# The second head group's attention product, ahead of the scale row and the first product

**Profile.** The page is one execution under the profiler, slowest core; times in us unless marked ns, Lnnn a source line. Parts: engine busy times, 40 slices in busy tenths (PEclk is TensorE's granted clock), DMA queues, the critical chain, the costliest instruction groups (busy, mean ns, idle before and its releaser), DMA issues.

```text
span 388.2 us, 7718 instructions
## 1 busy us (share of the span) xinstructions
PE 294.2 (76%) x1997; PEld 250.4 (64%) x1997; DVE 343.0 (88%) x1719; ACT 280.2 (72%) x692; POOL 268.7 (69%) x528
## 2 busy tenths in 40 slices
PE   1445749639889787979698969696988699769873
PEld 0224628328788676867586848484977589668772
DVE  3999987947989999999999999999899988967870
ACT  2875868557768988697868898988697967821663
POOL 6286266364768788697869788888778778564920
PEclk9999965555968997799869999998699958977996
DMA  7970202002020010202020202020203000000001
GB/s 225 244 218 11 65 0 68 0 0 68 1 67 2 16 52 18 62 16 66 16 66 15 66 15 67 7 74 3 79 1 80 1 16 0 3 14 15 0 29 41
DMA packets 26746, 17.53 MB, mean 45 GB/s; under 512 B 3608, under 2 KB 26700, under 8 KB 26703
## 3 DMA queue, kind: packets, MB, share of 16 engines
q1 hardware_dynamic: 26703, 17.05, 16.0%
HBM read 14.95 MB, written 2.10 MB: 44 GB/s over the span
## 4 chain that ended last, share of the span: by engine, by line
DVE 44%; PE 25%; POOL 11%; ACT 10%; issue 7%; DMA 1%; SPq 1%; POOLq 0%; DVEq 0%; ACTq 0%
DVE wk L1261 19%; DVE top L1255 16%; PE ps_o L712 7%; PE ps_a L749 5%; PE ps_b L818 3%; DVE negmax L1245 3%; DVE amax L1325 3%; PE ps_o L708 2%; PE ps_s L675 2%; ACT ex L967 2%; POOL rstd L420 2%; POOL ex L440 2%; PE ps_m L807 1%; DMA ctx_rem<-in_ctx_dram 1%; ACT kbd L910 1%
## 5 line engine op out<-in xcount | busy, mean ns | idle before, releaser
L1261 DVE MATCH_REPLACE8 wk<-top,wk 128x154 f32<-128x154 f32 x384 | 111.2, 302 | 0.0
L1255 DVE MAX8 top<-wk 128x8 f32<-128x154 f32 x384 | 88.8, 303 | 0.0
L749 PEld LDWEIGHTS ps_a<-diag,hid 128*128 128x128 f32 x648 | 84.0, 206 | 3.3 <-issue 2.1
L749 PE MATMUL ps_a<-diag,hid 128*128 128x128 f32 x648 | 83.6, 289 | 0.0
L675 PE MATMUL ps_s<-kbd,qT 128*128 128x308 f32 x128 | 53.1, 550 | 12.1 <-ACT ex L967 10.8
L692 PE MATMUL ps_b<-ident,ex 128*128 128x128 f32 x124 | 22.1, 307 | 36.7 <-ACT exT L973 15.2
L967 ACT ACTIVATE ex<-ps_s,negmax 128x154 f32<-128x154 f32 x128 | 47.7, 387 | 0.7 <-DVE negmax L1245 0.7
L712 PEld LDWEIGHTS ps_o<-vmain,exT 128*128 128x128 f32 x256 | 46.7, 272 | 0.0
L692 PEld LDWEIGHTS ps_b<-ident,ex 128*128 128x128 f32 x124 | 15.3, 156 | 46.6 <-issue 42.2
L712 PE MATMUL ps_o<-vmain,exT 128*128 128x33 f32 x256 | 45.3, 333 | 0.0
L675 PEld LDWEIGHTS ps_s<-kbd,qT 128*128 128x128 f32 x128 | 28.1, 243 | 23.1 <-ACT ex L967 15.2
(11 more groups left out here) (175 smaller groups left out, 673.1 us busy)
## 6 DMA issues: line engine op xcount, KB each, us to landing
wt<-in_fside_Bx8xSxS_dram SPq DMA_DIRECT2D x15, 616.0 KB, 4.4
out_dram<-res SPq DMA_DIRECT2D x16, 128.0 KB, 1.7
xs<-in_x_dram SPq DMA_DIRECT2D x1, 1536.0 KB, 8.7
hid<-in_L_ffn_w_dram SPq DMA_DIRECT2D x1, 1024.0 KB, 7.4
hid<-in_L_ffn_w_dram SPq DMA_DIRECT2D x2, 512.0 KB, 8.6
wt<-in_fside_Bx8xSxS_dram SPq DMA_DIRECT2D x4, 154.0 KB, 3.0
xs<-in_x_dram SPq DMA_DIRECT2D x2, 256.0 KB, 4.0
ctx_main<-in_ctx_dram SPq DMA_DIRECT2D x1, 256.0 KB
```

What stands on the lines that cost most here:

```text
L749: mm = pe.matmul(y[:, c * P:c * P + P], hid[:, c, col + k:col + k + P], diag[:, c, k], start=False, stop=(k == 2 and c == 4 * n + 3))
L1255: step(dve.max(top8[:, h], src[:, u, h]))
L1261: ins = dve.match_replace(wk[:, u, h], top8[:, h], src[:, u, h], KNOCKED)
```

**Old kernel.**

| what | value |
|---|---|
| median of 3 runs | 388.6 us (388.39 to 389.92) |
| the profiled execution | 390.02 us, span 388.2 us |
| VectorE (DVE) busy | 343.0 us, 88% |
| TensorE (PE) busy | 294.2 us, 76% |
| ScalarE (ACT) busy | 280.2 us, 72% |
| GpSimd (POOL) busy | 268.7 us, 69% |
| mean granted TensorE clock | 0.847 of full speed |
| chain that ended last, by engine | DVE 44%, PE 25%, POOL 11%, ACT 10% |

**Computes.**

```python
# B, S, D, H = 2, 1024, 256, 8 heads of 32; 154 keys; hidden width 1024
probs = softmax(einsum('bhqd,bhkd->bhqk', qh, kh))
top_mask = rank(-attention_weight) < 32          # ranks along the keys
probs = probs * top_mask
probs = probs / (probs.sum(-1) + 1e-5)
out = layernorm(einsum('bhqk,bhkd->bhqd', probs, vh)) * gamma + beta
x = x + tanh(g_xattn[0]) * out
h = act_quant(layernorm(x)) @ weight_quant(w1).T     # the first product
h = silu(depthwise_conv1d(h, conv_w, conv_b))        # 3 taps along the rows
x = x + tanh(g_ffn[0]) * (act_quant(h) @ weight_quant(w2).T)   # the second product
```

**Patch.** In TensorE's program, `attend(t, 1)` moves from behind `first_product(r)` to ahead of `scale_row(r)`; `attend(t, 0)` stays behind `first_product(r)`. The waits inside the functions, and the other engines' programs, stay as they are.

```diff
                 if live(r):
                     turn_xi(r)
+                if live(t) and i < LAST:
+                    attend(t, 1)
+                if live(r):
                     scale_row(r)
                     first_product(r)
                 if live(t) and i < LAST:
-                    attend(t, 1)
                     attend(t, 0)
```

**Effect.** New time over old: 1.0089, so slower.

The changed kernel took 391.31 us in the median of four runs (389.93 to 393.0), the kernel before 388.5 us in the same comparison: a ratio of 1.0089 with a 95% interval of 1.0045 to 1.0133. It is slower by 0.9%.

What follows compares the result with a forecast made beforehand. The prediction took VectorE's top-32 search, busy for 88% of the span, to set the pace. About -1.5 (early stages), +1 (later gates) and +1.5 (delays behind) gave +1 us: 389.6 us, range 386.0 to 393.5.

Steps and rivals of the forecast that it cites:

- The last attention product ends where it did: From the fifth tile on: the moved product waits for ScalarE's copy, so its end stays or moves back up to 0.47 us.
- Three early stages: Early stages without the wait for ScalarE's copy: about half a microsecond gained in each, about -1.5 us in sum.
- The term of -1.5 us: Early stages of the kernel: three may gain about half a microsecond each at the last attention product, about -1.5 us.
- The delays behind the first product: ScalarE's copy and exponentials come 2.10 us later; 0 to 0.3 us in each of ten stages reaches VectorE, +1.5 us.
- The sum, +1 us: Whole kernel: about -1.5 for early stages, +1 for later gates, +1.5 for delays behind; +1 us.
- the term of the start: Three early stages, free of the wait for ScalarE's copy, may gain about half a microsecond each: about -1.5 us.
- the term of the gates: Later stages: the moved product waits for ScalarE's copy of the scaled output out of the shared PSUM bank, +1 us.
- VectorE loses time to TensorE in one place: Start of the attention division: VectorE waited 13.6 us in eight stages for the last attention product, and nowhere else for TensorE.
- The rival: TensorE: scaled output mostly copied earlier, so the moved product fills 7.4 us of waiting; 381.2 us; chance of faster 0.19.

**Why the prediction came out as it did.**

The main cause: the moved attention product stands ahead of the first product and makes it late, and with it ScalarE's copy of it (the copy began 4.11 us after the turned rows' copy began, before 2.56 us). Behind that copy stand the next tile's exponentials on ScalarE and the rescaling on GpSimd; the exponentials hold up the next scores, and the scores VectorE's maximum. With the scale row put back in its old place and only the first product left behind the moved product, the kernel took 393.1 us (ratio 1.0142, interval 1.0072 to 1.0212), at least as slow as the change; with both attention products ahead of the first product it took 432.8 us, with 48.4 us of VectorE's time spent waiting for scores, ahead of which TensorE waited 41.4 us for exponentials. The change itself took 391.3 us against 388.5. So these runs show that the first product's lateness is enough for the loss. The way from it to VectorE is read from traces, and TensorE's clock has a part in it: in the changed kernel VectorE waited for the scores, 0.26 to 0.29 us in each of eight stages, where they took 2.42 us, and did not where they started later but took 1.30 us.

- *The last attention product ends where it did, or up to 0.47 us later, because the moved product must wait until ScalarE has copied the scaled output out of the shared bank; +1 us.* This gate was there: TensorE waited 10.4 us for it in ten stages. The +1 us does not show at the division, though: VectorE's wait for the last product went from 13.6 to 8.6 us between the two traces. Opening the gate earlier by exchanging two ScalarE instructions cut TensorE's wait to 7.6 us and left the kernel at 393.9 us; with the scale row put back no wait at the gate was left, and the loss stayed. The gate is not needed for the loss, although it stands on the chain that ended last in the changed kernel's trace.
- *Three early stages gain about half a microsecond each, -1.5 us.* Their waits at the division fell as forecast, from 2.73, 2.69 and 1.46 us to 1.75, 2.27 and 1.26 us, 1.6 us together. The step that failed is that this was booked as the whole account of the start. The first product's copy of the first tile came 1.46 us later (61.85 to 63.31 us), all that ScalarE does behind it too, and one stage on VectorE got the normalised row at 84.48 instead of 83.30 us, after a wait of 8.0 instead of 5.6 us. The term of -1.5 us measured +0.95 us at the fourth division (114.92 to 115.87 us). Other traces bear the sign out: with the change from stage 5 on only, that division started at 113.94 us, with the scale row put back at 117.03 us and with the gate opened earlier at 115.93 us.

The timeline of ScalarE in the start of the kernel before:

```profile
61.85 1.02 ACT L1077 ACTIVATE hraw<-ps_b 128x1024 f32<-128x1024 f32 x1 [1.03 <-PE ps_b L818]
...
66.13 1.25 ACT L957 ACTIVATE keep<-wk 128x1232 f16<-128x1232 f32 x1
67.53 0.51 ACT L1044 ACTIVATE scratch<-att,amean_root 128x256 bf16<-128x256 f32 x1 [0.16 <-POOL amean_root L470]
```

And of the changed kernel:

```profile
63.31 1.02 ACT L1079 ACTIVATE hraw<-ps_b 128x1024 f32<-128x1024 f32 x1 [1.03 <-PE ps_b L818]
...
67.59 1.25 ACT L959 ACTIVATE keep<-wk 128x1232 f16<-128x1232 f32 x1
68.71 0.52 ACT L1046 ACTIVATE scratch<-att,amean_root 128x256 bf16<-128x256 f32 x1
```

The mask's copy moves by the same 1.46 us, and the attention variance, the beginning of the chain to the normalised row, by 1.18 us.

- *The delays behind the first product reach VectorE with 0 to 0.3 us in each of ten stages, 1.5 us in all.* The path is the one forecast. The copy's delay was 1.55 us in the mean, not 2.10: that price had been read in a stretch with a granted clock of 0.50 (192.06 to 194.16 us), and in the changed kernel's stage at 212.68 us the moved product took 1.27 us at 1.00. VectorE's eight waits of 0.26 to 0.29 us make 2.2 us. What they cost in the end the traces do not show: the seven stages with such a wait from 159 to 282 us took 20.25 to 20.44 us against 19.9 us of VectorE's own work, but in the kernel before stages of 19.9 us changed with stages of 20.7 to 21.3 us that held a wait at the division.
- *The sum, +1 us, and the time of 389.6 us.* Measured +2.8 us and 391.3 us, in the range and on the slower side. That the sum came this near is in part luck: the term of the start had the wrong sign and the term of the gates does not show. The forecast gave no change a chance of 0.44 and a slower kernel 0.37.
- *VectorE loses time to TensorE in one place, the division.* This was too narrow: in the kernel before it already waited 2.0 us for the scores in two places, and that wait became 3.7 us in ten.
- *The rival: the moved product fills TensorE's 7.4 us of waiting for the scale row's input and the kernel takes 381.2 us.* Part of the wait at the division did go, 5.0 us between the two traces, but with the gate opened earlier it was 14.1 us again. It did not show in the end, as the scores and the normalised row became the later inputs; with the wait at the division almost gone, in the kernel with both products ahead, the time was the worst of all.

What stays open: the split of the 2.8 us, and whether the change brings TensorE's lower clock about. In the stretch from the fourth to the fourteenth division the two traces took 203.57 and 203.00 us, as the trace of the kernel before holds four waits at the division of 0.76 to 1.30 us in it, and the medians of the runs cannot be taken apart by stage. With the change from stage 5 on only, the loss was 0.3% (0.04 to 0.60%) instead of 0.9%, which would leave about half a per cent to the start, where the trace of the changed kernel shows 0.95 us; but the intervals overlap, and in the trace of the kernel changed from stage 5 on the same stretch took 206.42 us, longer than in the other two.

**What to carry to other kernels.**

Before moving work forward on an engine to fill its idle time, list who waits for what is pushed back, and follow each to the next stage: here the pushed-back product fed ScalarE and through it GpSimd, and both fed the bound engine's next inputs. An engine with a fixed order hands a delay on to everything that stands behind, even to work whose inputs are ready. Slack in a ring of waits beside the bound engine is a budget: with one product moved ahead the copy was 1.5 us later and the kernel lost 0.9%, with both it was another 2.6 us later and the kernel lost 11%. Look up the granted clock of a stretch before taking a price from it: the same product took 2.10 us at 0.50 and 1.27 us at 1.00.

**What the runs showed of the hardware.**

ScalarE kept its program order strictly: exponentials whose maximum was there at 214.48 us started at 216.73 us, behind the copy. The Trainium skill says so too (TensorE: Matmul & The Clock Gate, section "Architectural detail: the array is 16× 32×32, not 1× 128×128"): ScalarE's queue is strictly first in, first out. The trace agrees, with those 2.25 us.

TensorE's granted clock at the end of a stage differed between the traces. The view of windows, as PE, PEld, DVE, ACT and POOL busy with counts, then granted clock, DMA share and GB/s; the kernel before:

```profile
213.80:217.50 3.70, 3.56 (x25) 2.88 (x25) 3.63 (x17) 2.79 (x10) 2.90 (x6) 1.00 0.27 49
```

The changed kernel:

```profile
215.50:219.00 3.50, 3.48 (x16) 2.95 (x15) 3.43 (x16) 3.19 (x10) 2.30 (x3) 0.50 0.29 53
```

That is 2.4 GHz in the one and 1.2 GHz in the other, and the scores took 1.30 and 2.42 us. In the changed kernel TensorE had stood idle for 1.03 us ahead of the moved product in that stage; the moved product still ran at 1.00 (212.68 to 213.95 us), the first product at 0.57 in the mean (214.09 to 215.77 us). The kernel before has stages at the lower level too, with waits at the division instead (0.76 us in one whose scores took 2.26 us). Whether the change brings the lower level about was not tried. The mean clock of the runs was 0.844 with the change; with the scale row put back it was 0.865, as high as in the kernel before, and the time still 393.1 us.
